# A graph network on one core: implied waits taken out of two stages, and one semaphore per gathered half step

### What is the reference?

```python
h = jnp.maximum(_layernorm(x, axis=-1), 0.0)
# relational layer
W = jnp.einsum('rb,bio->rio', w_comp, weight)          # 8 bases, 16 types
msg = jnp.einsum('ni,rio->rno', h, W)[etypes, src]
x = x + segment_sum(msg, dst, num_segments=N_NODES) + h_bias
# two mean layers
h = jnp.maximum(_layernorm(x, axis=-1), 0.0)
h = _leaky(h @ enc_w + enc_b)
for l in range(2):
    agg = segment_sum(h[src], dst, num_segments=n) * inv_deg
    h = _leaky(agg @ lin_l_w[l] + lin_l_b[l] + h @ lin_r_w[l])
return x + h
```

### Which lines change?

Waits are left out where another wait of the same engine already implies them. In the relational stage the seven semaphores of a gathered half step become one, waited for once, ahead of the first statistics; the scatters of a half step share one too, and the finished rows get three buffers where there were two. Mean and variance of a half step are made by five operations on all seven tiles in place of seven aggregates and one addition. In the joined stage TensorE's waits for the turned copy and for the leaky step move to the head of an item.

```diff
-                rows = buf("rows", [P, 2, HALF, P])
+                rows = buf("rows", [P, KEPT, HALF, P])
...
-                s_gathered = [[psem(f"gathered{g}{j}") for j in range(HALF)] for g in range(GAT)]
+                s_gathered = [psem(f"gathered{g}") for g in range(GAT)]
...
                             nc.gpsimd.indirect_dma_start(
-                                agg, bass.IndirectOffsetOnAxis(ap=put_c[:, t:t + 1], axis=0), rows[:, q, j, :], None,
-                                bounds_check=N - 1, oob_is_err=False).then_inc(s_scattered[q][j], DMA)
+                                agg, bass.IndirectOffsetOnAxis(ap=put_c[:, t:t + 1], axis=0), rows[:, m % KEPT, j, :], None,
+                                bounds_check=N - 1, oob_is_err=False).then_inc(s_scattered[m % KEPT], DMA)
...
                         def find_open(m, q):
 
-                            dve.wait_ge(s_dstb[q], use(m, q))
-                            if at_least(m, 2):
-                                dve.wait_ge(s_carried, tile(m - 2, HALF - 1))
                             before_ = dst_b[:, q, 0:HALF * P].rearrange("p (t e) -> p t e", e=P)[:, :, 0:1]
                             nc.vector.tensor_tensor(open_[:, q, :, :], columns(q), before_.to_broadcast([P, HALF, P]),
                                                     ALU.is_equal).then_inc(s_open, 1)
 
                         def stats(m, q, lo, hi):
+                            if lo == 0:
+                                dve.wait_ge(s_gathered[m % GAT], HALF * turn_of(m))
                             for j in range(lo, hi):
-                                dve.wait_ge(s_gathered[m % GAT][j], turn_of(m))
                                 nc.vector.bn_stats(st6[:, q, j, :], gat[:, m % GAT, j, :]).then_inc(s_stat, 1)
 
                         def mean_var(m, q):
-                            for j in range(HALF):
-                                wait_apart(dve, s_dve_passed, (s_stat, tile(m, j)))
-                                nc.vector.bn_aggr(mv[:, q, j, :], st6[:, q, j, :]).then_inc(s_mv, 1)
-                            dve.wait_ge(s_mv, tile(m, HALF - 1))
-                            nc.vector.tensor_scalar(var[:, q, :], mv[:, q, :, 1], EPS, None, ALU.add).then_inc(s_var, 1)
+
+                            half = st6[:, q, :, :]
+                            dve.wait_ge(s_stat, tile(m, HALF - 1))
+                            nc.vector.tensor_tensor(apart[:], half[:, :, 1], half[:, :, 4], ALU.subtract).then_inc(s_small, 1)
+                            nc.vector.scalar_tensor_tensor(within[:], half[:, :, 2], P * EPS, half[:, :, 5],
+                                                           ALU.add, ALU.add).then_inc(s_small, 1)
+                            nc.vector.tensor_tensor(mean2[:, q, :], half[:, :, 1], half[:, :, 4], ALU.add).then_inc(s_small, 1)
+                            dve.wait_ge(s_small, m * 4 + 1)
+                            nc.vector.scalar_tensor_tensor(square[:], apart[:], 0.25, apart[:],
+                                                           ALU.mult, ALU.mult).then_inc(s_small, 1)
+                            dve.wait_ge(s_small, m * 4 + 4)
+                            nc.vector.scalar_tensor_tensor(var[:, q, :], within[:], 1.0 / P, square[:],
+                                                           ALU.mult, ALU.add).then_inc(s_var, 1)
 
...
                         def scales(m, q):
                             dve.wait_ge(s_std, m + 1)
-                            if at_least(m, 2):
-                                dve.wait_ge(s_h, tile(m - 2, HALF - 1))
                             nc.vector.reciprocal(rstd[:, q, :], std[:, q, :]).then_inc(s_rstd, 1)
                             dve.wait_ge(s_rstd, m + 1)
...
                         def message(m, q, j):
...
                             dve.wait_ge(s_part, tile(m, j))
-                            if at_least(m, 1):
-                                dve.wait_ge(s_summed, tile(m, j) - HALF)
...
-                            if at_least(m, 1):
-                                dve.wait_ge(s_biased, tile(m, j) - HALF)
                             nc.vector.scalar_tensor_tensor(sums[:, j, :], open_[:, q, j, :],
...
                         def normalize(m, q, j):
-                            act.wait_ge(s_shift, m + 1)
-                            if at_least(m, 2):
-                                act.wait_ge(s_turn, group(m - 2, 1))
+                            if j == 0:
+                                act.wait_ge(s_shift, m + 1)
+                                if at_least(m, 2):
+                                    act.wait_ge(s_turn, group(m - 2, 1))
                             nc.scalar.activation(h[:, q, j, :], gat[:, m % GAT, j, :], ACT.Relu, bias=shift[:, q, j:j + 1],
...
                             act.wait_ge(s_turn, group(m, a))
-                            if at_least(m, 2):
-                                act.wait_ge(s_y, tile(m - 2, HALF - 1))
                             nc.scalar.activation(ht[:, q, lo:hi, :], ht_ps[:, 0:(hi - lo) * P]
...
                         def begin(m, q, j):
...
                             act.wait_ge(s_y_high, tile(m, j))
-                            if at_least(m, 1) or j >= 2:
-                                act.wait_ge(s_acc, (m * HALF + j) * 6 - 10)
...
                         def add_bias(m, q, j):
                             act.wait_ge(s_carried, tile(m, j))
-                            if at_least(m, 1):
-                                act.wait_ge(s_rowed, tile(m, j) - HALF)
...
                         def keep_rows(m, q, j):
                             act.wait_ge(s_rowed, tile(m, j))
-                            if at_least(m, 2):
-                                act.wait_ge(s_scattered[q][j], use(m - 2, q))
-                            nc.scalar.activation(rows[:, q, j, :], row_ps[:, 0:P], ACT.Copy).then_inc(s_rows, 1)
+                            if m >= KEPT and j == 0:
+                                act.wait_ge(s_scattered[m % KEPT], HALF * DMA * (m // KEPT))
+                            nc.scalar.activation(rows[:, m % KEPT, j, :], row_ps[:, 0:P], ACT.Copy).then_inc(s_rows, 1)
...
                         def products(m, q, j):
-                            pe.wait_ge(s_ht, group(m, 0 if j < 4 else 1))
+                            if j in (0, 4):
+                                pe.wait_ge(s_ht, group(m, 0 if j < 4 else 1))
...
                         def sum_runs(m, q, j):
-                            pe.wait_ge(s_acc, (m * HALF + j) * 6 + 6)
+                            if m == HALVES - 1 and j >= HALF - 2:
+                                pe.wait_ge(s_acc, (m * HALF + j) * 6 + 6)
                             if j == 0:
                                 pe.wait_ge(s_same, m + 1)
...
                         def turn(n):
                             pe.wait_ge(s_h, n + 1)
-                            if n >= 2:
-                                pe.wait_ge(s_ht, n - 1)
...
-                        def wait_g_bank(n):
-
-                            if n >= 0:
-                                pe.wait_ge(s_leaky, n + 1)
-
                         def product(n):
-                            pe.wait_ge(s_ht, n + 1)
-                            wait_g_bank(n - 2)
...
                         def base_product(n):
                             d = block_of(n)
-                            pe.wait_ge(s_leaky, n + 1)
-                            if d >= 2:
-                                pe.wait_ge(s_kept, d - 1)
...
                         def sum_runs(i):
-                            pe.wait_ge(s_leaky, 3 * i + 3)
-                            pe.wait_ge(s_same, i + 1)
-                            if i:
-                                pe.wait_ge(s_carried, i * X_TILES)
...
                         def to_rows(i):
-                            pe.wait_ge(s_carried, (i + 1) * X_TILES)
-                            if i:
-                                pe.wait_ge(s_rows, i)
+                            if 3 * i + 7 > ITEMS + 2:
+                                pe.wait_ge(s_carried, (i + 1) * X_TILES)
...
                         for n in range(ITEMS + 6):
+                            if 1 <= n <= ITEMS:
+                                pe.wait_ge(s_ht, n)
+                            if 0 <= n - 3 < ITEMS:
+                                pe.wait_ge(s_leaky, n - 2)
                             if 1 <= n <= ITEMS:
                                 product(n - 1)
...
                         def normalize(n, lo, hi):
                             b, k = n // 3, n % 3
-                            if lo == 0:
+                            if lo == 0 and k == 0:
                                 act.wait_ge(s_shift, b + 1)
-                                act.wait_ge(s_base, n + 1)
-                                if n >= 2:
-                                    act.wait_ge(s_turn, n - 1)
                             for j in range(lo, hi):
...
```

(55 more changed lines are left out.)

### What did one profiled run look like?

The page is one execution under the profiler, slowest core; times in us unless marked ns, Lnnn a source line. Parts: engine busy times, 40 slices in busy tenths (PEclk is TensorE's granted clock), DMA queues, the critical chain, the costliest instruction groups (busy, mean ns, idle before and its releaser), DMA issues. The chain is left out here.

```text
span 3836.4 us, 58598 instructions
## 1 busy us (share of the span) xinstructions
PE 2445.5 (64%) x13938; PEld 1787.5 (47%) x13938; DVE 3009.3 (78%) x8321; ACT 1882.8 (49%) x4979; POOL 2473.3 (64%) x2363
## 2 busy tenths in 40 slices
PE   0679999999996777777777777357777770000000
PEld 0445555555553565565655656357777770000000
DVE  3579999999997888888888887558888882455567
ACT  0346666666664777777777777124455540000000
POOL 0367777777776566666666665777666655777630
PEclk9989999999998999999999999679999995555555
DMA  8776666666752888888888885569999996999999
GB/s 261 314 236 207 205 201 201 202 203 206 213 181 93 288 256 258 265 260 266 263 268 268 266 268 168 191 222 337 384 386 388 386 347 226 329 394 416 416 418 379
DMA packets 662046, 1058.43 MB, mean 276 GB/s; under 512 B 73809, under 2 KB 379395, under 8 KB 655282
## 3 DMA queue, kind: packets, MB, share of 16 engines
q1 hardware_dynamic: 485420, 596.00, 48.0%
q10 hardware_dynamic: 94752, 302.03, 19.8%
q0 software_dynamic: 81536, 156.64, 12.9%
HBM read 593.25 MB, written 485.07 MB: 281 GB/s over the span
## 5 line engine op out<-in xcount | busy, mean ns | idle before, releaser
L947 PE MATMUL y_ps_rel<-w_basis,ht_rel 128*128 128x512 f32 x1568 | 756.3, 605 | 56.4 <-DVE two_rel L816 56.4
L1694 POOL DMA_INDIRECT gat_l<-base_and_means,src_c x392 | 452.4, 1154 | 193.5 <-issue 104.1
L1085 POOL DMA_INDIRECT base_and_means<-rows_node,odd_c x392 | 397.7, 1015 | 266.4 <-DVE rows_node L1390 160.3
L669 POOL DMA_INDIRECT gat_rel<-in_x_dram,src_c x392 | 406.1, 1036 | 155.8 <-issue 77.5
L1245 ACT ACTIVATE h_node<-base_node,shift_node,rstd_node 128x128 f32<-128x128 f32 x1176 | 502.4, 489 | 1.6 <-DVE shift_node L1335 1.6
L678 POOL DMA_INDIRECT agg<-rows_rel,put_c x392 | 402.2, 1026 | 134.5 <-issue 105.2
L1699 POOL DMA_INDIRECT means<-late_l,put_c x336 | 356.2, 1060 | 186.9 <-issue 98.1
L1076 POOL DMA_INDIRECT term_node<-agg,src_c x392 | 391.5, 999 | 128.5 <-issue 119.7
L816 DVE SCALAR_TENSOR_TENSOR two_rel<-y_ps_rel,coef,two_rel 128x128 f32<-128x128 f32 x1568 | 437.8, 340 | 0.4 <-PE y_ps_rel L947 0.4
L947 PEld LDWEIGHTS y_ps_rel<-w_basis,ht_rel 128*128 128x128 f32 x1568 | 267.1, 193 | 266.8 <-issue 173.0
L1624 DVE TENSOR_TENSOR last_z_l<-last_z_l,node_done_l 128x1024 f32<-128x1024 f32 x98 | 120.1, 1225 | 295.5 <-DMA node_done_l<-means 295.5
(11 more groups left out here) (168 smaller groups left out, 6130.7 us busy)
## 6 DMA issues: line engine op xcount, KB each, us to landing
pairs_l<-base_and_means SPq DMA_DIRECT2D x196, 512.0 KB, 7.5
base_and_means<-zero_row SPq DMA_DIRECT2D x49, 1024.0 KB
means<-zero_row SPq DMA_DIRECT2D x49, 1024.0 KB
first_node<-in_x_dram SPq DMA_DIRECT2D x196, 256.0 KB
term_node<-agg SPq DMA_DIRECT2D x196, 256.0 KB
x<-base_node SPq DMA_DIRECT2D x196, 256.0 KB
base_and_means<-done_node SPq DMA_DIRECT2D x196, 256.0 KB
z<-node_done_l ACTq DMA_DIRECT2D x196, 256.0 KB, 7.3
```

Source lines behind the costliest of these rows:

```text
L669: nc.gpsimd.indirect_dma_start(gat[:, g, j, :], None, x, bass.IndirectOffsetOnAxis(ap=src_c[:, t:t + 1], axis=0)).then_inc(s_gathered[g][j ...
L947: nc.tensor.matmul(y_ps[(q + j) % 2][:, c * 512:(c + 1) * 512], ht[:, q, j, :], w_basis[:, 4 * c:4 * c + 4, :], start=True, stop=True).the ...
L1085: nc.gpsimd.indirect_dma_start(pair.rearrange("n (k f) -> (n k) f", k=2), bass.IndirectOffsetOnAxis(ap=odd_c[:, t:t + 1], axis=0), rows[:, ...
L1694: nc.gpsimd.indirect_dma_start(gat[:, q, j, :], None, source, bass.IndirectOffsetOnAxis(ap=src_c[:, t:t + 1], axis=0)).then_inc(s_gathered ...
```

### How long did it take before?

| | before |
|---|---|
| median of 3 runs | 3835.34 us |
| the profiled execution's own time | 3838.52 us |
| its span | 3836.4 us |
| PE, matmul | 2445.5 us busy (64%) |
| DVE | 3009.3 us busy (78%) |
| ACT | 1882.8 us busy (49%) |
| POOL | 2473.3 us busy (64%) |
| mean DMA rate | 276 GB/s |

### What was predicted before the run?

GpSimd was taken to bound the relational stage and a loop between ScalarE and TensorE the joined stage. 6 to 15 us less against 3 us more gave 3828 us, range 3806 to 3844.

### What happened to the run time?

The kernel now needs 0.55% more time.

The changed kernel takes 3856.54 us (median of ten runs, 3853.1 to 3867.67) against 3837.14 us of ten runs of the kernel before beside it: the ratio is 1.0055, interval 1.0041 to 1.0069. It is slower, by 19 us.

What follows compares the result with a forecast made beforehand.

Steps and rivals of the forecast that it cites:

- GpSimd sets the pace: Relational stage, 150 to 1150 us: GpSimd bounds it, with a gather of 1.040 us and a scatter of 1.027 us per tile.
- the change touches none of that: Relational stage: the change leaves GpSimd's gathers, scatters and 0.30 us issue gaps as they are; VectorE has room, waiting 71.9 us.
- VectorE's phase would shift: Relational stage: statistics wait for all seven gathered tiles, shifting VectorE some 3 us against GpSimd, one time only.
- The strongest way to slower: Relational stage: the earlier gather wait repeats in 56 half steps, GpSimd's scatters wait for VectorE's rows; 3890 us; slower overall 0.11.
- The longer tail, put at 3 us: End of the relational stage: the earlier wait for all seven gathered tiles lengthens the tail by about 3 us.
- The gain in the joined stage, put at 6 to 15 us: Joined stage, ScalarE and TensorE loop: removed waits following a blocking wait, two per item, 294 items, save 6 to 15 us.
- the estimate of 10 to 25 ns each: Joined stage: saving for each removed wait that follows a wait that blocks, 10 to 25 ns.
- the sum: Whole kernel: 6 to 15 us less from the joined stage against 3 us more, about 3828 us.

### Why was the prediction wrong?

Forecast: 3828 us, most likely no difference. Measured: 3856.54 us, slower by 0.55%.

**The main cause.** In the relational stage GpSimd issues gathers and scatters without a pause, 0.30 us apart, so the stage is as long as these instructions. An instruction that meets VectorE's comparison of 896 columns (1.08 us, once per half step for the run mask, once for the carry mask) is held, and how long depends on the place: nothing if the comparison starts about 0.2 us after a GpSimd instruction, 0.85 us if it starts 1.2 us after one. The change, a wait for all seven gathered tiles one message earlier together with shorter statistics, moved the run mask's comparison from 0.33 us lost per half step to 0.64. Between the fifth and the 54th half step GpSimd's instructions took 38.2 us more than their medians (were held) instead of 24.6, and that stretch took 930.0 us instead of 916.2: 13.8 of the 19.2 us by which the two profiled spans differ. With the two comparisons of a half step left out of the changed kernel it took 3816.58 us, 40.0 us less, and the same stretch 889.8 us, 40.2 us less; no instruction of GpSimd was held. With two more operations of 0.2 us ahead of the comparison, more work for VectorE, the changed kernel took 3832.06 us; with six more 3864.56 us. With a semaphore and a wait for each gathered tile put back into it, it took 3829.25 us.

The Trainium skill says in "SBUF — State Buffer", section "SBUF: two separate sides", that VectorE and GpSimd share one pair of ports as an exclusive lock, which a VectorE operation with two SBUF inputs takes against a GpSimd operation that reads SBUF; whichever starts first has it for the whole instruction. The traces agree where the comparison holds GpSimd: both comparisons read two SBUF operands, and a GpSimd scatter beside one took 1.82 us instead of 1.01; the mixing operations, which read one operand from PSUM, hold nothing. They do not agree for the whole instruction the other way: the comparison took 1.06 to 1.09 us (673 of 674 in seven traces; the other took 1.14) whether or not a GpSimd instruction had begun ahead of it. That the port is what is held, no run here shows by itself.

**"GpSimd sets the pace" was right, "the change touches none of that" was the step that failed.** The prediction took GpSimd's mean durations, 1.040 and 1.027 us, as fixed costs. But from the fifth to the 54th half step they contained 24.6 us of being held, over medians of 0.975 and 1.015 us, and single rows of the timeline before, such as a gather of 1.86 us, would have shown it. It also said that VectorE's phase would shift by some 3 us against GpSimd "once", and counted that as free. The shift came: the run mask's comparison moved from 11.6 to 13.5 us after the end of its half step's last gather (medians). Its price, put at nothing, was the result: 13.6 us more of held instructions.

**The strongest way to slower was another one.** It was that GpSimd's scatters would come to wait for VectorE's rows, 3890 us. They did not: every gap of GpSimd from 250 to 1150 us is still 0.30 or 0.31 us.

**The longer tail, put at 3 us, was right:** from the 54th half step to the last scatter it is 39.2 us against 36.6, and the kernel before with nothing but the wait for all seven gathered tiles has 39.4.

**The gain in the joined stage, put at 6 to 15 us, was nothing.** From the first to the last row product it takes 1125.6 us in both kernels. In the loop between ScalarE and TensorE the three idle times of an item are 0.57, 0.75 and 0.69 us in both. So the waits removed there, also those behind a wait that blocks, cost nothing that the traces show; the estimate of 10 to 25 ns each had no row behind it.

**Two terms were not in the sum.** From the last scatter to the joined stage's first addition it takes 19.5 us instead of 16.5. The difference is in GpSimd's DRAIN, the instruction with which it ends its part of the stage: 8.73 us instead of 5.30, before and then after (shortest, median and longest in ns, then the start):

```profile
L645 POOLq DRAIN  x1: 5298/5298/5298, 1224.7 to 1224.7; - x1
```

```profile
L647 POOLq DRAIN  x1: 8728/8728/8728, 1238.3 to 1238.3; - x1
```

(The rest of the hand-over is 0.4 us shorter.) Of the eight kernels traced, all four with one gather semaphore per half step have a DRAIN of 8.73 us and 19.5 or 19.6 us in all, and all four with one per tile 5.30 us and 16.1 to 16.5 us. Why the DRAIN is longer with fewer semaphores no run shows, and it stays open.

From that first addition to the first row product it takes 37.7 us instead of 34.9. Here TensorE works at the lower of its two clock levels for longer. The stretches of before and after in which the granted clock rose (the clock is the third number from the end):

```profile
1250.00:1255.00 5.00, 3.78 (x8) 1.36 (x8) 2.83 (x9) 3.62 (x11) 3.78 (x5) 0.66 1.05 384
1255.00:1260.00 5.00, 3.49 (x26) 2.95 (x26) 4.34 (x13) 3.44 (x8) 3.78 (x5) 1.00 1.05 396
```

```profile
1270.00:1275.00 5.00, 4.28 (x11) 2.22 (x12) 3.48 (x8) 3.80 (x10) 3.78 (x5) 0.50 1.05 399
1275.00:1280.00 5.00, 4.31 (x20) 3.79 (x19) 2.81 (x12) 1.74 (x5) 3.70 (x4) 0.61 1.05 397
```

Before, the clock left 0.50 (1.2 GHz) 14.6 us after the first addition, which was at 1238.8 us; after, 23.5 us behind the one at 1255.4 us. The eight traces agree that this is where the time goes: in three the clock rose 13.8 to 14.6 us after the first addition and the first row product came after 34.9 us, in five it rose 22.1 to 23.5 us after it and the product came after 37.1 to 37.8 us. But the change does not decide which. The kernel before with nothing but the whole-gather wait rose late, and the changed kernel without its comparisons early. Nor does the time for which TensorE had been idle before its first matmul there (29.3 us before, 31.9 after): it was 32.1 us in the changed kernel without comparisons, which rose early, and 28.9 us in the one with the gather waits per tile put back, which rose late. So these 2.8 us go with the clock in all eight traces, though no run set the clock by itself, and that the change brought them is not shown.

**Parts that do not add up.** On the kernel before, the wait for all seven gathered tiles alone gave 3846.32 us and the five operations for mean and variance alone 3829.3 us, against 3839.21 us of the kernel before beside them: +7 and -10 us. Both together, in the change, give +19. Each part moves the same comparison along GpSimd's cadence, and the loss along it rises from 0 to about 1 us and falls back. My forecasts for these two runs moved every comparison by one amount and missed: VectorE's wait for the gather ends at different points of the cadence, and some half steps do not wait at all. That the two together came out slower is a matter of where the comparison happened to fall.

### What carries over to other kernels?

Where GpSimd issues indirect DMAs back to back, look at the spread of their durations before you call the mean a fixed cost: here a few at 1.8 us among many at 1.0 were instructions that VectorE held, and what the other engines did beside them in the timeline named the holder. Then a change of the other engine's order can move the time by phase alone, here by 32 us (3832 against 3865) for spare operations that cost nothing themselves. So an edit that looks like a gain or a loss has to be told from its phase by the held time, what the instructions took above their median. Waits that are already met may be left in: without them the joined stage took the same 1125.6 us from its first to its last row product.

### What was not expected of the hardware?

A GpSimd gather or scatter that starts while a VectorE comparison of two 128x896 SBUF operands (1.08 us) has more than about 0.2 us still to run is held until the comparison ends: in seven traces all 422 instructions that took over 0.1 us more than their median ended 0.84 to 0.89 us after a comparison's end, and the longest took 2.03 us in place of 1.01. (One did not fit: it started 0.02 us after a comparison, took its usual time, and the comparison took 1.14 us.) Of GpSimd's 1.0 us only the beginning can be held: in the same traces no instruction that had been running for over 0.06 us when the comparison started was held by it. A comparison that started 0.25 us after one instruction and ended 0.01 us after the start of the next left them at 1.01 and 0.97 us.
